# Sigmoid attention on one core: nine pieces of 512 columns a quad, and another order of stack chunks, turns and moves

## The diff under test

CUTS now has nine entries, all 512 columns wide: the two former tiles of 256 columns are joined with two pieces of key block 0's columns 512 to 1023. The matmul that first touches a bank is named in FIRST_TOUCH. Chunks of the next quad's stacks are built after tiles 5, 6 and 8, and the last one after tile 0 of the quad itself; the first quad's chunks use banks 4 to 7. The turned sums have two buffers. VectorE spreads the moves of the quad before between the masks, and turns the low half ahead of the last six moves and the residual.

```diff
-CUTS = [[(0, 0, 512)], [(3, 384, 128), (1, 128, 384)], [(2, 256, 256)], [(0, 512, 512)], [(1, 512, 512)],
-        [(2, 512, 512)], [(3, 512, 512)], [(4, 512, 512)], [(7, 896, 128), (5, 640, 384)], [(6, 768, 256)]]
+CUTS = [[(0, 0, 512)], [(3, 384, 128), (1, 128, 384)], [(2, 256, 256), (0, 512, 256)], [(6, 768, 256), (0, 768, 256)],
+        [(1, 512, 512)], [(2, 512, 512)], [(3, 512, 512)], [(4, 512, 512)], [(7, 896, 128), (5, 640, 384)]]
+FIRST_TOUCH = [(0, 0, 512), (0, 512, 256)]
-DIAGONALS = [0, 1, 2, 7, 8, 9]
+DIAGONALS = {0: 1, 1: 2, 2: 1, 3: 1, 7: 1, 8: 2}
-HIGH_HALF_FIRST = 3
+HIGH_HALF_FIRST = 2
-STACK_AT = {5: ("q", 0), 6: ("q", 1), 7: ("k", 0), 8: ("k", 1)}
-CHUNKS = [("q", 0), ("q", 1), ("k", 0), ("k", 1)]
+CHUNKS = [("q", 0), ("k", 0), ("q", 1), ("k", 1)]
+STACK_AHEAD_AT = {5: ("q", 0), 6: ("k", 0), 8: ("q", 1)}
+STACK_OWN_AT = {0: ("k", 1)}
+STACKED_BEFORE = {0: 2, 2: 3, 3: 4}
...
-        squares = work[:, 0:T]
+        squares = [work[:, n * T:(n + 1) * T] for n in range(2)]
...
-            return psum[:, n * HALF:(n + 1) * HALF] if s == 0 else acc[:, 0:HALF]
+            return psum[:, (4 + n) * HALF:(5 + n) * HALF] if s == 0 else acc[:, 0:HALF]
...
             def scores(s, t):
+                if t in STACKED_BEFORE:
+                    pe.wait_ge(stack_ready, s * len(CHUNKS) + STACKED_BEFORE[t])
+                if tile_number(s, t) == 1:
+                    pe.wait_ge(stack_ready, len(CHUNKS))
...
             for s in range(QUADS):
-                pe.wait_ge(stack_ready, (s + 1) * len(CHUNKS))
                 for t in range(NT):
                     scores(s, t)
                     n = tile_number(s, t) - BEHIND
                     if n >= 0:
                         weigh(n // NT, n % NT)
-                    if t in STACK_AT and s < QUADS - 1:
-                        stack(s + 1, STACK_AT[t])
+                    if t in STACK_AHEAD_AT and s < QUADS - 1:
+                        stack(s + 1, STACK_AHEAD_AT[t])
+                    if t in STACK_OWN_AT and s > 0:
+                        stack(s, STACK_OWN_AT[t])
...
             def turn(s, half):
                 dve.wait_ge(steps_done, tile_number(s, NT - 1 if half else LOW_HALF_DONE) + 1)
-                if half == 0 and s > 0:
-                    dve.wait_ge(rows_ready, s * MOVES)
+                if half == 0 and s > 1:
+                    dve.wait_ge(rows_ready, (s - 1) * MOVES)
...
-            prepare(0, 0)
             for chunk in CHUNKS:
                 stacked(0, chunk)
+            prepare(0, 0)
             for s in range(QUADS):
-                last = s == QUADS - 1
+                if s > 0:
+                    stacked(s, ("k", 1))
                 mask(s, 0)
-                mask(s, 1)
                 if s > 0:
                     turn(s - 1, 1)
+                moves(s - 1, 0, 2)
+                mask(s, 1)
+                moves(s - 1, 2, 5)
                 mask(s, 2)
-                if s > 0:
-                    finish(s - 1)
-                turn(s, 0)
+                moves(s - 1, 5, 10)
+                mask(s, 3)
+                turn(s, 0)
+                moves(s - 1, 10, MOVES)
+                if s > 0:
+                    residual3(s - 1)
+                next_stacked(s, ("q", 0))
+                if s < QUADS - 1:
+                    prepare(s + 1, (s + 1) % 2)
...
+                next_stacked(s, ("k", 0))
                 mask(s, 7)
-                if not last:
-                    stacked(s + 1, ("k", 1))
+                next_stacked(s, ("q", 1))
                 mask(s, 8)
-                mask(s, 9)
```

More of the change, by code:

```diff
@@ L536, in mix_and_sigmoid_attention @@
         rest = in_work()
-        squares = work[:, 0:T]
-        out_rows = work[:, T:T + NB * QUAD * DH1].rearrange("p (n j d) -> p n j d", n=NB, j=QUAD)
+        squares = [work[:, n * T:(n + 1) * T] for n in range(2)]
+        out_rows = work[:, 2 * T:2 * T + NB * QUAD * DH1].rearrange("p (n j d) -> p n j d", n=NB, j=QUAD)
         a = [z_t[:, n * 2 * T:(n + 1) * 2 * T].rearrange("p (j q) -> p j q", j=QUAD) for n in range(RING1)]
@@ L767, in weigh @@
                     pe.wait_ge(acc_read[0], s)
-                    pe.wait_ge(stack_ready, min(s + 1, QUADS) * len(CHUNKS))
+                    pe.wait_ge(stack_ready, (s + 1) * len(CHUNKS))
                 if t == HIGH_HALF_FIRST:
@@ L778, in weigh @@
                         m = pe.matmul(acc[32 * j:32 * j + 32, q0:q0 + width], values[s % 2][:, i, j, :],
-                                      a[n % RING1][:, j, col:col + width], start=(i == 0), stop=True, skip_group_check=True)
+                                      a[n % RING1][:, j, col:col + width], start=((i, q0, width) in FIRST_TOUCH), stop=True, skip_group_check=True)
                     col += width
@@ L973, in mask @@
             def mask(s, t):
-                n, count = tile_number(s, t), len(CUTS[t])
+                n, count = tile_number(s, t), DIAGONALS[t]
                 dve.wait_ge(attn_ready, 2 * n + 2)
@@ L993, in turn @@
                 dve.wait_ge(steps_done, tile_number(s, NT - 1 if half else LOW_HALF_DONE) + 1)
-                if half == 0 and s > 0:
-                    dve.wait_ge(rows_ready, s * MOVES)
+                if half == 0 and s > 1:
+                    dve.wait_ge(rows_ready, (s - 1) * MOVES)
                 cut = slice(half * HALF, (half + 1) * HALF)
-                nc.vector.transpose(squares[:, cut], acc[:, cut]).then_inc(acc_read[half], 1)
+                nc.vector.transpose(squares[s % 2][:, cut], acc[:, cut]).then_inc(acc_read[half], 1)
             def move(s, n):
@@ L1007, in move @@
                 nc.vector.tensor_copy(out_rows[32 * c:32 * c + 32, :, j, :],
-                                      squares[32 * j:32 * j + 32, :].rearrange("p (n c d) -> p n c d", n=NB, c=QUAD)[:, :, c, 0:DH1]
+                                      squares[s % 2][32 * j:32 * j + 32, :].rearrange("p (n c d) -> p n c d", n=NB, c=QUAD)[:, :, c, 0:DH1]
                                       ).then_inc(rows_ready, 1)
@@ L1023, in apply3, with moves, next_stacked, split_experts @@
                 norm_apply(nc, dve, norm3, g, y3[:, rows(g), :], y3[:, rows(g), :], x3_ready)
[L1025 to L1029, removed]
+            def moves(s, first, last):
+                if s >= 0:
+                    for n in range(first, last):
+                        move(s, n)
+            def next_stacked(s, chunk):
+                if s < QUADS - 1:
+                    stacked(s + 1, chunk)
+            def split_experts():
+                dve.wait_ge(experts_loaded, 16 * EXPERT_LOADS)
+                nc.vector.tensor_copy(experts["w1_hi"][:, :], experts["w1"][:, :]).then_inc(w1_high, 1)
+                dve.wait_ge(w1_high, 1)
+                nc.vector.tensor_tensor(experts["w1_lo"][:, :], experts["w1"][:, :],
+                                        experts["w1_hi"][:, :].bitcast(F32), ALU.subtract)
@@ L1041, in _ @@
                 mask(s, 2)
+                moves(s - 1, 5, 10)
+                mask(s, 3)
+                turn(s, 0)
+                moves(s - 1, 10, MOVES)
                 if s > 0:
-                    finish(s - 1)
-                turn(s, 0)
-                if last:
-                    statistics3(0)
[L1047 to L1051, removed]
-                    statistics3(1)
[L1053 to L1057, removed]
+                    residual3(s - 1)
@@ L1058, in _ @@
+                next_stacked(s, ("q", 0))
+                if s < QUADS - 1:
+                    prepare(s + 1, (s + 1) % 2)
+                else:
+                    statistics3(0)
+                    split_experts()
+                    statistics3(1)
+                next_stacked(s, ("k", 0))
                 mask(s, 7)
-                if not last:
-                    stacked(s + 1, ("k", 1))
+                next_stacked(s, ("q", 1))
                 mask(s, 8)
-                mask(s, 9)
@@ L1065, in _ @@
             turn(QUADS - 1, 1)
-            finish(QUADS - 1)
+            moves(QUADS - 1, 0, MOVES)
+            residual3(QUADS - 1)
             last_part["vector"](dve)
```

## The program it belongs to

```python
H, HD = 16, 128 // 16
x_h = x.reshape(B, T, H, HD)
Q = x_h * jnp.sign(bv_q)
K = x_h * jnp.sign(bv_k)
V = x_h * jnp.sign(bv_v)
scores = jnp.einsum('bqhd,bkhd->bhqk', Q, K) * HD ** -0.5
attn = jnp.where(causal, jax.nn.sigmoid(scores * 4.0), 0.0)
out = jnp.einsum('bhqk,bkhd->bqhd', attn, V)
x = _layernorm(x + out.reshape(B, T, D))
```

## The kernel as it stood

| what | value |
|---|---|
| time, median of 3 | 673.25 us (673.23 to 673.76) |
| profiled execution, own time | 678.39 us |
| its span | 676.5 us |
| TensorE matmul busy | 597.7 us (88%) |
| ScalarE busy | 473.8 us (70%) |
| VectorE busy | 453.3 us (67%) |
| granted TensorE clock, mean | 0.947 |
| sigmoid attention (first to last L857) | 427 to 587 us |

### Profiler output for the unedited kernel

The page is one execution under the profiler, slowest core; times in us unless marked ns, Lnnn a source line. Parts: engine busy times, 40 slices in busy tenths (PEclk is TensorE's granted clock), DMA queues, the critical chain, the costliest instruction groups (busy, mean ns, idle before and its releaser), DMA issues. The chain is left out here.

```text
span 676.5 us, 11945 instructions
## 1 busy us (share of the span) xinstructions
PE 597.7 (88%) x4331; PEld 351.9 (52%) x4331; DVE 453.3 (67%) x1364; ACT 473.8 (70%) x849; POOL 55.7 (8%) x143
## 2 busy tenths in 40 slices
PE   5799999999999999999888875788888888759995
PEld 4565556665566655555448864222222232238884
DVE  3666777667766667777642687465655655887887
ACT  4687877877877878778750455697877888834542
POOL 0111111111111111111121000000000000000000
PEclk9899999999999999999999797698988999959998
DMA  5000000000000000000004020000000000000000
GB/s 190 1 2 1 1 0 1 1 1 1 1 1 1 1 1 1 2 1 1 2 0 153 1 65 0 1 1 1 1 1 1 1 1 1 1 1 1 0 33 32
DMA packets 4442, 8.66 MB, mean 13 GB/s; under 512 B 896, under 2 KB 2976, under 8 KB 4128
## 3 DMA queue, kind: packets, MB, share of 16 engines
q1 hardware_dynamic: 4384, 7.90, 3.4%
HBM read 6.85 MB, written 1.05 MB: 12 GB/s over the span
## 5 line engine op out<-in xcount | busy, mean ns | idle before, releaser
L297 ACT ACTIVATE a_e<-a_e,a_min 128x1024 f32<-128x1024 f32 (+7 forms) x256 | 195.3, 765 | 37.8 <-DVE a_min L355 37.0
L355 DVE CUSTOM_DVE_ANT_0 a_e<-psum,a_masks 128x1024 f32<-128x1024 f32 (+7 forms) x256 | 179.9, 754 | 40.8 <-PE psum L208 40.7
L857 ACT ACTIVATE z_t<-psum 128x1024 f32<-128x1024 f32 (+1 forms) x160 | 137.8, 951 | 27.3 <-PE psum L756 26.9
L223 PE MATMUL psum<-a_e,a_vs 128*64 128x512 f32 (+3 forms) x768 | 142.5, 498 | 5.0 <-POOL a_vs L420 4.2
L223 PEld LDWEIGHTS psum<-a_e,a_vs 128*64 128x64 f32 x768 | 47.4, 136 | 80.6 <-issue 43.2
L778 PE MATMUL psum<-z_t,m_v 128*32 128x512 f32 (+3 forms) x768 | 82.3, 517 | 4.5 <-DVE z_t L978 4.5
L208 PE MATMUL psum<-a_qh,a_kh 64*128 64x384 f32 (+3 forms) x384 | 74.3, 382 | 4.2 <-DVE a_min L355 4.2
L420 POOL TENSOR_TENSOR a_vs<-a_v,a_rec 128x128 f32<-128x128 f32 x128 | 52.1, 407 | 299.9 <-DVE a_rec L363 209.6
L208 PE MATMUL psum<-a_qh,a_kl 64*128 64x384 f32 (+3 forms) x384 | 67.1, 343 | 0.0
L208 PE MATMUL psum<-a_ql,a_kh 64*128 64x384 f32 (+3 forms) x384 | 66.7, 342 | 0.0
L208 PEld LDWEIGHTS psum<-a_qh,a_kh 64*128 64x128 f32 x384 | 36.7, 186 | 41.2 <-DVE a_min L355 23.4
(11 more groups left out here) (157 smaller groups left out, 804.4 us busy)
## 6 DMA issues: line engine op xcount, KB each, us to landing
z_t<-in_x_t SPq DMA_DIRECT2D x2, 512.0 KB, 5.2
m_work<-in_x_rows SPq DMA_DIRECT2D x1, 1024.0 KB, 4.7
m_choice<-in_choices SPq DMA_DIRECT2D x1, 1024.0 KB, 6.4
z_t<-in_w SPq DMA_DIRECT2D x2, 512.0 KB
out<-z_t SPq DMA_DIRECT2D x4, 256.0 KB, 2.1
z_t<-in_w_kq SPq DMA_DIRECT2D x1, 896.0 KB, 8.5
z_t<-in_w_v SPq DMA_DIRECT2D x1, 512.0 KB, 5.3
wo<-in_w_o SPq DMA_DIRECT2D x1, 512.0 KB, 9.2
```

Source lines behind the costliest of these rows:

```text
L223: m = pe.matmul(z_acc[h * DH0:(h + 1) * DH0, c0:c1], v_scaled[i][:, h, :], e[h][i][:, c0:c1], start=(PLACE[i] == 0), stop=True, skip_group ...
L297: nc.scalar.activation(e[h][i][:, :], e[h][i][:, :], ACT.Exp, bias=row_min[:, h, i:i + 1], scale=-1.0, accum_out=row_sum[:, h, i:i + 1]).t ...
L355: nc.vector.tensor_tensor_reduce(e[h][i][:, :], scored(s, what, i, h), masks[:, T - w:T], 1.0, LARGEST, ALU.add, ALU.min, row_min[:, h, i: ...
L857: nc.scalar.activation(a[n % RING1][:, 2 * pair:2 * pair + 2, 0:width_of(t)], slot_of(s, t, pair), ACT.Sigmoid, scale=4.0 * DH1 ** -0.5).t ...
```

## Measured

Change in run time: -2.7%.

The changed kernel takes 655.45 us, median of 4 runs (652.44 to 658.75), against 673.24 us before (673.15 to 673.76). The ratio is 0.9727, with a 95% interval of 0.9673 to 0.9781. It is 17.8 us faster, at the lower end of the predicted range; 12.75 us were forecast.

A forecast was written before the change was run, and what follows sets the result against it. ScalarE's sigmoid activations were taken as the bound, waiting on TensorE. Gains of 9, 1.5, 2.5 and 1 us sum to 14 us, less 1 us for weight loads; predicted 660.5 us, range 655 to 667.

The forecast's parts named there:

- ScalarE sets the pace, and its long gap is TensorE's wait for the turn of the low half: Sigmoid stage, 427 to 587 us: ScalarE about nine tenths activations; first-chunk gaps of 1.38 to 2.16 us in six quads.
- The gaps shrink to 0.2 us, 9 us in all: At each next quad's first stack chunk, six ScalarE gaps totalling 10.3 us shrink to 1.2 us: 9 us gained.
- The falls of the clock stay, perhaps elsewhere, and neither add nor give much: Sigmoid stage: falls of TensorE's granted clock, seen in four places, stay, perhaps elsewhere, with little gain or loss.
- Two activations fewer a quad and no short tiles, 1.5 and 2.5 us, less 1 us for weight loads: ScalarE's sigmoid tiles: 18 activations instead of 20 give 1.5 us, full tiles 2.5 us; TensorE's extra weight loads cost 1 us.
- At the head the first scores wait for two copied chunks instead of four, about 1 us: Stage head: two fewer copied chunks, 2 x 0.69 us, about 1 us after what later copies and new order give back.
- The strongest way to the other side, falls of the clock in every quad of a denser TensorE, 675 us: Seven quads losing 2.5 us each through clock falls, stack chunks and two-piece tiles eat the gain: 675 us; slower, chance 0.04.

## Afterwards

### Why the direction was right and the gain came out larger

The kernel went from 673.24 to 655.45 us. The main cause is one wait: before, TensorE built the first stack chunk of the next quad at a place where VectorE had not yet turned the low half of the accumulator, because sixteen moves and a residual stood ahead of it. ScalarE, which sets the pace, then lost 1.38 to 2.16 us in each of six quads. With the turn alone put ahead of ten of the moves and the residual, the kernel before took 662.74 us, some 11 us less. With the changed kernel's turn alone put back behind the moves it took 671.82 us, and with the chunk moved one tile later as well, so that it no longer waited, 654.72 us. The second cause is the nine equal tiles in place of ten, some of them short: about 0.8 us a quad. Put back to ten tiles the changed kernel took 663.84 us, but 0.5 us a quad of that is a new gap, where a chunk followed a short tile.

The steps one by one:

- **ScalarE sets the pace, and its long gap is TensorE's wait for the turn of the low half.** Right. With that wait gone ScalarE is busy 19.3 to 19.5 us of 20, and its idle time ahead of the sigmoids fell from 27.3 to 8.4 us.
- **The gaps shrink to 0.2 us, 9 us in all.** Right for the gaps. At full clock the term is smaller: a quad went from 19.57 to 18.26 us with the turn alone ahead, 1.31 us each, 7.9 us in six. The 9 us counted in three gaps of 1.87 to 2.16 us, which stood where the clock fell; without a fall the gap was 1.38 us. The turn alone gave 10.5 us against the median of 673.24 us, so some 2.6 us came on top of the full-clock term.
- **The falls of the clock stay, perhaps elsewhere, and neither add nor give much.** This step failed. Before, the granted clock fell from 1.00 to 0.50 at three of the six waits, and those quads took 21.1, 21.1 and 22.5 us instead of 19.6: 5.9 us in the profiled execution. With the turn put back behind the moves in the changed kernel, four of six waits came with a fall, at 1.5 us each. Each of the seven falls began between 0.3 us before the end of a wait and 1.3 us after it. In the five kernels in which the chunk did not wait, not one fall stands in the 35 quads behind the first ones. The prediction saw that the gaps of 0.96, 1.16 and 1.81 us stood where the clock was low, but did not tie them to the wait just ahead. They came with the same wait and went with it. Of the four windows with a low clock that it counted, the first (0.87) holds the head of the stage, where the clock is low after the change too. The medians differ by 17.8 us and the profiled executions by 23.5 us. Of these 23.5 us 3.5 lie in the layers before the stage; for the rest, fewer falls in the timed executions of before than in its profiled one are likely, but not shown. Of 13 further executions of the kernel before, the three of 670.3 to 671.0 us had a mean granted clock of 0.954 to 0.959, and the five of 678.3 to 680.1 us one of 0.941 to 0.945, which fits.
- **Two activations fewer a quad and no short tiles, 1.5 and 2.5 us, less 1 us for weight loads: 3 us.** Mis-sized. The rows themselves gave 0.3 and 0.52 us a quad over seven or eight quads, 6 us, and I cut them down twice. Measured: the quad goes from 18.26 us, with the turn ahead in the old tiles, to 17.40 us, 6.0 us over seven quads, of which the spread chunks are 0.6 us. The 13th piece of a quad (12 before), for whose weight loads 1 us was taken off, cost nothing that shows.
- **At the head the first scores wait for two copied chunks instead of four, about 1 us.** Right: ScalarE's wait there went from 4.94 to 4.09 us, 0.85 us less.
- **The strongest way to the other side, falls of the clock in every quad of a denser TensorE, 675 us.** The opposite happened. TensorE, busy for 16.6 to 17.5 us of 20 before, was busy for 18.5 to 18.7 us after, with the clock at 1.00.

Without any fall the sum would have been 7.9 + 6.0 + 0.85 = 14.8 us. The remaining 3 us of the 17.8 are the size of two falls of 1.5 us; how many falls the timed executions of before had was not measured. (The prediction's own terms add up to 13 us, its time stands 12.75 us below 673.25.) The Trainium skill, "TensorE: Matmul & The Clock Gate", section "What's actually happening", says that the default state of the array's clock is throttled and activity releases it. The traces agree in direction: all seven falls from 2.4 to 1.2 GHz came with a stretch in which TensorE's matmuls were idle for 1.28 to 1.70 us, and the kernels without the wait, where TensorE's matmuls were idle for at most 0.70 us at a time in the quads behind the first (but for the stage's last 1.1 us), had none. Five stretches of 1.28 to 1.69 us came without a fall.

Spreading the chunks over the quad, another visible part of the change, had next to no share: with the chunks back after tiles 5 to 8 the changed kernel took 655.27 us. What stays open is why some waits are followed by a fall of the clock and others of the same length are not.

### What to carry to other kernels

When the pacing engine has one gap per iteration that is longer than its neighbours, follow it through the engine that feeds it to the last thing that one waits for; here it was an item in a third engine's queue, and in the changed kernel either moving that item earlier or asking for its product one tile later was worth 16 to 17 us. The wait that idled TensorE cost its own length here and, in 7 of 12 cases, a stretch at half clock with it: count the short gaps that follow a long one with the long one. Take a term at what its rows give; of the 5 us by which this forecast fell short, 3 us are the tiles' terms, cut from 6 us to 3.

### What the runs showed of the hardware

- With idle stretches of TensorE's matmuls of 1.28 to 1.70 us came a granted clock of 0.50 (1.2 instead of 2.4 GHz) for 3 to 4 us, and once for nearly 7 us. It came with 7 of 12 such waits: three of six in the kernel before, where it raised a quad from 19.6 to 21.1 or 22.5 us, and four of six with the turn put back behind the moves, where it raised one from 19.2 to 20.6 or 20.7 us. What sets the two kinds of wait apart is not shown.
- A sigmoid activation took 0.95 us of ScalarE's time for 1024 elements a partition and 0.55 us for 512, so that two of 512 take 0.15 us more than one of 1024. The Trainium skill, "ScalarE: Activation LUTs", section "Rules for kernel authors", gives about 0.3 us for each ACTIVATE with a bias operand and 0.83 ns an element, by which an estimate for 1024 elements is 1.15 us. The measured mean duration, for a call that names no bias, was 1.05 us, and that decides here. Back to back they overlap: 135.5 us busy for 144.
